# A two-layer attention kernel on one core: in the grouped-query stage the keys are projected once a key head, and the queue copies them a second time

## The chip, the cores and the metric

The kernel runs on one core of a Trainium2 chip. The metric is device time in microseconds (us), lower is better; the result of a set of runs is their median. A core has a matmul engine (TensorE, PE in the profile), a vector engine (VectorE, DVE), a scalar engine (ScalarE, ACT), GpSimd (POOL) and the sync engine, whose queue (SPq) issues all the DMAs here.

## The reference, cut to what matters

Two layers run one after the other on `x`, 8 batches of 256 tokens by 512. The first is a transformer layer: self-attention, cross-attention and an MLP. The second, the subject here, is a grouped-query cross-attention with 32 query heads of 16 numbers and 8 key/value heads, so that 4 query heads share one key head:

```python
q = hidden_state @ Wq + bq                  # 512 -> 512
k = encoder_hidden_state @ Wk + bk          # 512 -> 128 (8 key heads x 16)
v = encoder_hidden_state @ Wv + bv          # 512 -> 128
q = q.reshape(b, l, KVH, GROUPS, HD).transpose(0, 2, 3, 1, 4)
k = k.reshape(b, s, KVH, HD).transpose(0, 2, 1, 3)
scores = jnp.einsum('bkgld,bksd->bkgls', q, k) * scale
scores = scores + encoder_attention_mask[:, :, None, :, :]
attn = jax.nn.softmax(scores, axis=-1)
out = jnp.einsum('bkgls,bksd->bkgld', attn, v)
out = out.transpose(0, 3, 1, 2, 4).reshape(b, l, H)
out = out @ Wo + bo
x = out + hidden_state                      # then a layer norm
```

## The kernel before

Five stages follow each other with a barrier between: `self`, `cross`, `mlp`, `gqa` and a last norm. Only the `gqa` stage has `small` set (heads of 16), and only it is touched. It has 8 batches, 0 to 7. Each engine has its own program; they meet at semaphores.

**Slots and units.** A batch is attended in 32 slots, one query head ("unit") a slot. In slot t PE turns the probabilities of unit t-5 (4 transposes, L574), every fourth slot multiplies four units with the values (16 matmuls, L596; slots 10, 14, 18, 22, 26, 30 and so on), and computes the scores of unit t+1 (2 matmuls, L563). DVE adds the mask to unit t and takes its maximum (L756), takes the reciprocal of the sums of unit t-2 (L747), and copies every other unit's turned probabilities out of PSUM (L765). ACT takes the exponentials of unit t (L473, two halves) and copies the other turned units (L466). POOL scales the probabilities (L421). `head_of` and `LAG`, `SUM_LAG` set these distances.

**Projections of the next batch** are spread over the slots of the batch that is being attended, by `table`: each row has a name, an index, the two slots of its halves and a slot in `part_hi`/`part_lo`. The first batch's projections form a prologue, in table order, before any slot. Each product is done in three passes (high x high, high x low, low x high, L92 to L94). A q or k projection takes 24 matmuls of 256 columns in two halves of 12; ACT then writes `part_hi` (L457) and DVE `part_lo` (L724), which ends in `proj_free`. Before the change k has two such projections (`("k", 0)` in slots 19 and 21, `("k", 1)` in slots 23 and 25): `Wk`, 128 columns wide, is laid out in 512 columns with zeros between, every key head twice, since two query heads with neighbouring numbers lie in different halves of their 32 rows. The values take four halves of 6 matmuls in slots 27, 28, 30 and 31.

**Stacks.** The scores multiply 96 rows at once, three stacked copies of high and low parts. The sync engine builds these stacks with DMAs from `part_hi`/`part_lo` (`stack`, L362): four classes of rows by three parts, 12 DMAs of 64 KB for each of q0, k0, q1 and k1, in this order. A stack waits for its projection (`proj_free`) and, since `q_stack` and `k_stack` hold one batch, for the units of the batch before that still read the same half: q0 and k0 for unit 16, q1 and k1 for all 32. After k1 the same queue loads the mask of the next batch (L348) and its encoder tiles (L343). DVE needs that mask in slot 7 (`MASK_SLOT`, L699), where it negates it.

**Start of the stage.** POOL zeroes the k bias, the k columns of `w_hi` and `w_lo` (L402, L403) and `value` (L404). ACT waits for the weights' zeros, DVE for the values' (`value_zero`) before its first instruction, the copy of `x` to `xn` (L683) that PE transposes. `over_batches` runs batch 0 straight, batches 1 to 6 in a loop of two a turn, and batch 7 straight; batch 7 has no projections beside it.

## Time and profile before

| what | us |
|---|---|
| median of 3 runs (1814.03 to 1819.17) | 1814.65 |
| span of the profiled execution | 1814.4 |
| first instructions of the gqa stage (POOL, the k bias) | at 1254.3 |
| first mask addition of batch 0, of batch 1 | 1289.5, 1350.4 |
| batches 0 to 6, one after the other | 60.9, 59.2, 67.2, 57.9, 65.3, 57.8, 61.8 |
| first mask addition of batch 7 | 1719.6 |
| end of the gqa stage | 1781.9 |

The profiled execution took 1814.4 us, which is also its span; the median of the runs is 0.25 us above it. A batch is counted from its first mask addition on DVE (L756) to that of the next. Batches 3 and 5 begin a new turn of the loop.

### The profile page before, as it was taken

The numbers are of one execution on the slowest core, as the hardware profiler recorded it, in microseconds if no ns is written. First come the engines' busy times: TensorE is split into PE (matmuls) and PEld (weight loads), VectorE is DVE, ScalarE is ACT, GpSimd is POOL, SyncE is SP. The second block draws the span as 40 slices with busy tenths as digits, with TensorE's granted clock in tenths as the row PEclk, the third lists the DMA queues.
The fourth block names the chain that finished last, engine by engine and source line by source line (L and its number), as shares of the span: only waits on it lengthen the run. The fifth ranks groups of instructions, "written<-read, shape, count | busy, mean of one in ns | idle before, by whom it ended". The sixth has DMA issues, their size and how long they took to land. (4 is left out here: it accounts for less than half of the span.)

```text
span 1814.4 us, 37954 instructions
## 1 busy us (share of the span) xinstructions
PE 1545.6 (85%) x11264; PEld 1308.9 (72%) x11264; DVE 1324.9 (73%) x4139; ACT 1084.5 (60%) x3241; POOL 659.6 (36%) x599
## 2 busy tenths in 40 slices
PE   4889999985888888985599999997699889989981
PEld 4677777755777677763499999997678778777861
DVE  4888888865788788884766666655487778777886
ACT  3677676753666666663533333333487778777881
POOL 0444444440444443441000000001266556555673
PEclk9899999986999999997799999998799989989996
DMA  7223222205333233322400000002322222222102
GB/s 251 75 64 78 68 76 67 76 21 175 87 82 81 79 87 86 82 61 66 139 1 1 0 0 0 0 1 78 99 63 63 71 73 55 65 70 78 48 24 105
DMA packets 125327, 122.21 MB, mean 67 GB/s; under 512 B 26208, under 2 KB 105952, under 8 KB 125152
## 3 DMA queue, kind: packets, MB, share of 16 engines
q1 hardware_dynamic: 125152, 120.23, 23.8%
q8 instruction: 67, 1.10, 0.3%
q14 instruction: 108, 0.88, 0.2%
HBM read 40.46 MB, written 4.19 MB: 25 GB/s over the span
## 5 line engine op out<-in xcount | busy, mean ns | idle before, releaser
L421 POOL TENSOR_TENSOR gqa_prob<-gqa_prob,gqa_inv 128x512 f32<-128x512 f32 x256 | 264.3, 1043 | 222.7 <-DVE gqa_inv L747 220.0
L473 ACT ACTIVATE gqa_prob<-gqa_prob,gqa_neg_max 128x256 f32<-128x256 f32 x512 | 254.5, 500 | 49.6 <-DVE gqa_neg_max L756 49.3
L421 POOL TENSOR_TENSOR cross_prob<-cross_prob,cross_inv 128x512 f32<-128x512 f32 x128 | 142.6, 1114 | 244.9 <-DVE cross_inv L747 244.9
L756 DVE CUSTOM_DVE_ANT_0 gqa_prob<-bank,gqa_masks 128x256 f32<-128x256 f32 x512 | 194.4, 417 | 39.3 <-PE bank L563 25.9
L421 POOL TENSOR_TENSOR self_prob<-self_prob,self_inv 128x512 f32<-128x512 f32 x128 | 141.6, 1107 | 216.7 <-DVE self_inv L747 216.7
L952 ACT ACTIVATE mlp_ring<-bank,mlp_b_col 128x256 f32<-128x256 f32 x128 | 60.9, 476 | 208.9 <-DVE mlp_hid_lo L1047 122.7
L473 ACT ACTIVATE self_prob<-self_prob,self_neg_max 128x256 f32<-128x256 f32 x256 | 128.2, 503 | 76.0 <-DVE self_neg_max L756 75.8
L574 PE MATMUL bank<-ident,gqa_prob 128*128 128x128 f32 x1024 | 160.5, 281 | 10.0 <-issue 4.1
L473 ACT ACTIVATE cross_prob<-cross_prob,cross_neg_max 128x256 f32<-128x256 f32 x256 | 127.9, 503 | 51.0 <-DVE cross_neg_max L756 50.6
L563 PE MATMUL bank<-gqa_k_stack,gqa_q_stack 96*128 96x256 f32 x512 | 129.9, 337 | 30.9 <-DVE gqa_neg_max L756 28.6
L92 PE MATMUL bank<-mlp_xt_hi,mlp_w_hi 128*128 128x256 f32 x512 | 145.5, 284 | 8.1 <-DVE mlp_xt_lo L1081 8.1
L93 PE MATMUL bank<-mlp_xt_lo,mlp_w_hi 128*128 128x256 f32 x512 | 145.5, 284 | 0.0
L94 PE MATMUL bank<-mlp_xt_hi,mlp_w_lo 128*128 128x256 f32 x512 | 145.5, 284 | 0.0
L921 POOL TENSOR_TENSOR x<-x,mlp_b_row 128x512 f32 (+1 forms) x16 | 25.0, 1584 | 313.9 <-DVE mlp_xn L1061 288.1
L574 PEld LDWEIGHTS bank<-ident,gqa_prob 128*128 128x128 f32 x1024 | 121.2, 144 | 18.0 <-issue 9.1
L756 DVE CUSTOM_DVE_ANT_0 self_prob<-self_prob,self_offset 128x256 f32<-128x256 f32 x256 | 116.2, 489 | 24.3 <-DVE self_prob L799 24.3
L756 DVE CUSTOM_DVE_ANT_0 cross_prob<-cross_prob,cross_offset 128x256 f32<-128x256 f32 x256 | 113.6, 479 | 25.2 <-DVE cross_prob L799 25.2
L563 PEld LDWEIGHTS bank<-gqa_k_stack,gqa_q_stack 96*128 96x128 f32 x512 | 80.1, 197 | 67.5 <-DVE gqa_neg_max L756 49.1
L92 PE MATMUL bank<-mlp_w_hi,mlp_hid_hi 128*128 128x512 f32 x256 | 101.5, 397 | 21.3 <-DVE mlp_hid_lo L1047 21.3
L765 DVE COPY gqa_prob_t<-bank 128x512 f32<-128x512 f32 x128 | 87.2, 681 | 39.3 <-PE bank L574 39.1
L466 ACT ACTIVATE cross_prob_t<-bank 128x512 f32<-128x512 f32 x128 | 75.3, 588 | 65.2 <-PE bank L574 61.0
L466 ACT ACTIVATE gqa_prob_t<-bank 128x512 f32<-128x512 f32 x128 | 75.3, 589 | 55.9 <-PE bank L574 55.1
(191 smaller groups left out, 5004.1 us busy)
## 6 DMA issues: line engine op xcount, KB each, us to landing
self_k_stack<-self_part_hi SPq DMA_DIRECT2D x128, 64.0 KB, 2.0
self_q_stack<-self_part_hi SPq DMA_DIRECT2D x128, 64.0 KB, 2.0
cross_q_stack<-cross_part_hi SPq DMA_DIRECT2D x128, 64.0 KB, 2.0
cross_k_stack<-cross_part_hi SPq DMA_DIRECT2D x128, 64.0 KB, 2.0
mlp_ring<-in_L_xattn_w SPq DMA_DIRECT2D x32, 256.0 KB, 4.3
gqa_q_stack<-gqa_part_hi SPq DMA_DIRECT2D x128, 64.0 KB, 2.0
gqa_k_stack<-gqa_part_hi SPq DMA_DIRECT2D x128, 64.0 KB, 2.0
x<-in_x SPq DMA_DIRECT2D x8, 512.0 KB, 8.0
```

What stands on the lines that cost most here:

```text
L92: nc.tensor.matmul(out, sh, mh, start=first, stop=False)
L93: nc.tensor.matmul(out, sh, ml, start=False, stop=False)
L94: return nc.tensor.matmul(out, sl, mh, start=False, stop=last)
L421: nc.gpsimd.tensor_tensor(pr, pr, inv[:, u % PROBS, :].rearrange("p (t a) -> p t a", a=1) .broadcast_to([P, TOK, TOKENS]), ALU.mult).then_ ...
L466: nc.scalar.activation(prob_t[:, u % (2 * QUAD), :, :].rearrange("p t n -> p (t n)"), pt_bank[u % 2][:, :], ACT.Copy).then_inc(s.pt_odd if ...
L473: ins = nc.scalar.activation(pr, pr, ACT.Exp, bias=neg_max[:, u % PROBS, h:h + 1], scale=-1.0, accum_out=sums[:, u % PROBS, h:h + 1])
L563: ins = nc.tensor.matmul(score_bank[u % 2][:, t * TOKENS:(t + 1) * TOKENS], q_stack[:, q_group, t * P:(t + 1) * P], k_stack[:, k_group, :] ...
L574: ins = nc.tensor.transpose(pt_bank[u % 2][:, c:c + P], prob[:, u % PROBS, t, kt * P:(kt + 1) * P], ident[:, :])
L756: ins = nc.vector.tensor_tensor_reduce(out=prob[:, t % PROBS, h, :], in0=src, in1=offset[:, buf, h, :], scale=1.0, scalar=BIG, op0=ALU.add ...
L765: nc.vector.tensor_copy(prob_t[:, u % (2 * QUAD), :, :].rearrange("p t n -> p (t n)"), pt_bank[1][:, :]).then_inc(s.pt_odd, 1)
L921: nc.gpsimd.tensor_tensor(tile, tile, b2_row[:, :].rearrange("p (a d) -> p a d", a=1), ALU.add).then_inc(s.x_biased, 1)
L952: nc.scalar.activation(lin[:, n % 2, c], bank[:, c], ACT.Identity, bias=bias)
```

## The change

Keys are now projected once a key head. `Wk` takes 32 columns a key head (16 and 16 zeros), `KW` = 256 columns in all, so k is one projection of 24 matmuls, `("k", 0)`, in slots 19 and 21; `("k", 1)` is gone. The second copy, at the other half of the 32 rows, is made by DMAs: for every class and part one DMA of 32 rows and one of the first 16 rows, to a neighbouring group, 24 DMAs in one run. `k_stack` has two buffers, one for even and one for odd batches, so its stack waits for the batch before the last; it is zeroed by POOL at the start, ahead of `value`. The scores wait for a class of k at units 0, 2, 8 and 10. The values become one projection with two halves of 12 matmuls, in slots 27 and 30, and one addition of the bias.

```diff
-    cols = {"q": 0, "k": D, "o": 2 * D, "v": 3 * D}
-    NC = 3 * D + KVD
+    KW = kv_heads * ROWS if small else D
+    cols = {"q": 0, "k": D, "o": D + KW, "v": 2 * D + KW}
+    NC = 2 * D + KW + KVD
...
-    part_slots = 4 if small else 2
+    part_slots = 3 if small else 2
+    stack_bufs = 2 if small else 1
...
+    k_stack = sb("k_stack", [K, stack_bufs, D // ROWS, TOKENS], F32R)
...
                  ("turn_enc", 0, 12, 12, None), ("turn_enc", 1, 13, 13, None), ("k", 0, 19, 21, 2),
-                 ("k", 1, 23, 25, 3), ("v", 0, 27, 28, None), ("v", 1, 30, 31, None)]
+                 ("v", 0, 27, 30, None)]
...
+            if small and u[0] == "k":
+                passed(sp, s.scores_done, at(prv(prv(p)), NU, NU), s.sp_passed)
+                for r in range(CLASSES):
+                    for part in range(3):
+                        for c in range(2):
+                            rows = ROWS // (c + 1)
+                            src = (part_lo if part == 2 else part_hi)[r * ROWS:r * ROWS + rows, part_slot[u], :, :]
+                            dst = k_stack[part * ROWS + c * HD:(part + 1) * ROWS, p[1] % 2,
+                                          2 * r + c:2 * r + c + 2 * CLASSES + 1:2 * CLASSES, :]
+                            sp.dma_start(dst.bitcast(F32), src.bitcast(F32)).then_inc(s.stacked[u][r], 16)
+                return
...
-            nc.gpsimd.memset(w_hi[:, :, D:2 * D].bitcast(F32), 0.0).then_inc(s.weight_zero, 1)
-            nc.gpsimd.memset(w_lo[:, :, D:2 * D].bitcast(F32), 0.0).then_inc(s.weight_zero, 1)
+            nc.gpsimd.memset(w_hi[:, :, D:D + KW].bitcast(F32), 0.0).then_inc(s.weight_zero, 1)
+            nc.gpsimd.memset(w_lo[:, :, D:D + KW].bitcast(F32), 0.0).then_inc(s.weight_zero, 1)
+            nc.gpsimd.memset(k_stack[:, :, :, :].bitcast(F32), 0.0).then_inc(s.stack_zero, 1)
             nc.gpsimd.memset(value[:, :, :, :, :], 0.0).then_inc(s.value_zero, 1)
...
-                for key in "qk":
-                    pe.wait_ge(s.stacked[(key, u // HALF)][u % CLASSES], at(b, 16 * N_DMA, 16 * N_DMA))
+                for key in "q" if small else "qk":
+                    pe.wait_ge(s.stacked[(key, u // HALF)][u % CLASSES], at(b, 16 * N_DMA[key], 16 * N_DMA[key]))
+            if small and u in (0, 2, 8, 10):
+                pe.wait_ge(s.stacked[("k", 0)][h // REP], at(b, 16 * N_DMA["k"], 16 * N_DMA["k"]))
```

**PE, slots 22 and 23 of a batch in the loop.** Before, in the order of the program (`gqa_prob` turned, values multiplied, scores, and then the first of the 12 matmuls of the first half of `("k", 1)`):

```order
L574 MATMUL bank<-ident,gqa_prob 128x128 x4
L596 MATMUL bank<-gqa_prob_t,gqa_value 32x256 x8
L53 REGISTER_ALU
L563 MATMUL bank<-gqa_k_stack,gqa_q_stack 128x256 x2
L53 REGISTER_ALU
L574 MATMUL bank<-ident,gqa_prob 128x128 x4
L53 REGISTER_ALU
L563 MATMUL bank<-gqa_k_stack,gqa_q_stack 128x256 x2
L53 REGISTER_ALU
L92 MATMUL bank<-gqa_xt_hi,gqa_w_hi 128x256
L93 MATMUL bank<-gqa_xt_lo,gqa_w_hi 128x256
L94 MATMUL bank<-gqa_xt_hi,gqa_w_lo 128x256
```

The same place in the changed kernel (L595, L617 and L584 are the lines of L574, L596 and L563):

```order
L595 MATMUL bank<-ident,gqa_prob 128x128 x4
L617 MATMUL bank<-gqa_prob_t,gqa_value 32x256 x8
L53 REGISTER_ALU
L584 MATMUL bank<-gqa_k_stack,gqa_q_stack 128x256 x2
L53 REGISTER_ALU
L595 MATMUL bank<-ident,gqa_prob 128x128 x4
L53 REGISTER_ALU
L584 MATMUL bank<-gqa_k_stack,gqa_q_stack 128x256 x2
L595 MATMUL bank<-ident,gqa_prob 128x128 x4
L53 REGISTER_ALU
L584 MATMUL bank<-gqa_k_stack,gqa_q_stack 128x256 x2
```

The 12 matmuls that stood behind the scores of slot 23 are gone, as are the 12 of slot 25; PE goes from one slot's scores straight to the next slot's transposes.

**SP, the end of a stacking round (the first one, written out).** Before, behind the last DMA of q1, come the DMAs of k1, then the mask and the encoder tiles of the next batch:

```order
L362 DMA gqa_q_stack<-gqa_part_hi 32x2x256
L362 DMA gqa_k_stack<-gqa_part_hi 32x2x256 x2
L362 DMA gqa_k_stack<-gqa_part_lo 32x2x256
L362 DMA gqa_k_stack<-gqa_part_hi 32x2x256 x2
L362 DMA gqa_k_stack<-gqa_part_lo 32x2x256
L362 DMA gqa_k_stack<-gqa_part_hi 32x2x256 x2
L362 DMA gqa_k_stack<-gqa_part_lo 32x2x256
L362 DMA gqa_k_stack<-gqa_part_hi 32x2x256 x2
L362 DMA gqa_k_stack<-gqa_part_lo 32x2x256
L348 DMA gqa_masks<-in_mask_Bx1xSxS_ff 128x2x256
L343 DMA gqa_xn<-in_ctx 128x512 x2
```

In the changed kernel the last two of the 24 DMAs of k stand ahead of q1, and behind q1 comes the mask:

```order
L364 DMA gqa_k_stack<-gqa_part_lo 32x2x256
L364 DMA gqa_k_stack<-gqa_part_lo 16x2x256
L374 DMA gqa_q_stack<-gqa_part_hi 32x2x256
L374 DMA gqa_q_stack<-gqa_part_lo 32x2x256
L374 DMA gqa_q_stack<-gqa_part_hi 32x2x256 x2
L374 DMA gqa_q_stack<-gqa_part_lo 32x2x256
L374 DMA gqa_q_stack<-gqa_part_hi 32x2x256 x2
L374 DMA gqa_q_stack<-gqa_part_lo 32x2x256
L374 DMA gqa_q_stack<-gqa_part_hi 32x2x256 x2
L374 DMA gqa_q_stack<-gqa_part_lo 32x2x256
L374 DMA gqa_q_stack<-gqa_part_hi 32x2x256
L349 DMA gqa_masks<-in_mask_Bx1xSxS_ff 128x2x256
```

The round has 48 stack DMAs as before, but 12 of them moved from behind the last wait of the batch (q1's) to ahead of it, and 12 of the 24 for k are now half as high.

## Rows read from the trace of the kernel before

**Rows 1.** The page: busy time by engine, and the landing time of a k stack DMA.
```profile
PE 1545.6 (85%) x11264; PEld 1308.9 (72%) x11264; DVE 1324.9 (73%) x4139; ACT 1084.5 (60%) x3241; POOL 659.6 (36%) x599
...
gqa_k_stack<-gqa_part_hi SPq DMA_DIRECT2D x128, 64.0 KB, 2.0
```

**Rows 2.** Busy time by window: units 23-26 and 27-31 of batch 5, 23-26 of batch 7.
```profile
core 0: us, PE busy (x) PEld busy (x) DVE busy (x) ACT busy (x) POOL busy (x), PEclk, DMA share, GB/s
1643.54:1650.31 6.77, 6.77 (x67) 6.02 (x65) 5.71 (x25) 6.12 (x21) 4.12 (x4) 1.00 0.29 73
1650.31:1657.74 7.43, 7.43 (x75) 6.68 (x73) 5.94 (x29) 6.51 (x23) 5.16 (x5) 1.00 0.24 61
1754.78:1760.28 5.50, 4.58 (x44) 3.25 (x42) 4.73 (x23) 5.30 (x21) 4.14 (x5) 1.00 0.00 0
```

**Rows 3.** Timeline of PE: 12 matmuls of a k half, and the next row.
```profile
1580.68 0.28 PE L92 MATMUL bank<-gqa_xt_hi,gqa_w_hi 128*128 128x256 f32 x1
...
1582.00 0.28 PE L94 MATMUL bank<-gqa_xt_hi,gqa_w_lo 128*128 128x256 f32 x1
1582.12 0.60 PE L574 MATMUL bank<-ident,gqa_prob 128*128 128x128 f32 x4
```

**Rows 4.** Timeline of SPq: the starts of k0, q1, k1 and the mask, batch 4.
```profile
1520.57 1.24 SPq L362 DMA_DIRECT2D gqa_k_stack<-gqa_part_hi  x2
...
1532.31 0.59 SPq L362 DMA_DIRECT2D gqa_q_stack<-gqa_part_hi  x1
...
1540.86 1.24 SPq L362 DMA_DIRECT2D gqa_k_stack<-gqa_part_hi  x2
...
1548.77 0.39 SPq L348 DMA_DIRECT2D gqa_masks<-in_mask_Bx1xSxS_ff  x1
```

**Rows 5.** Waits of DVE for the mask: all, and batches 0, 2, 4, 6.
```profile
DVE gqa_masks L699 <- DMA gqa_masks<-in_mask_Bx1xSxS_ff: 17.9, 5, 8.1
1308.93 0.43 DVE L699 TENSOR_SCALAR gqa_masks<-gqa_masks 128x512 f32<-128x512 f32 x1 [8.13 <-DMA gqa_masks<-in_mask_Bx1xSxS_ff]
1427.01 0.43 DVE L699 TENSOR_SCALAR gqa_masks<-gqa_masks 128x512 f32<-128x512 f32 x1 [3.74 <-DMA gqa_masks<-in_mask_Bx1xSxS_ff]
1552.00 0.43 DVE L699 TENSOR_SCALAR gqa_masks<-gqa_masks 128x512 f32<-128x512 f32 x1 [2.11 <-DMA gqa_masks<-in_mask_Bx1xSxS_ff]
1675.44 0.43 DVE L699 TENSOR_SCALAR gqa_masks<-gqa_masks 128x512 f32<-128x512 f32 x1 [2.48 <-DMA gqa_masks<-in_mask_Bx1xSxS_ff]
```

**Rows 6.** Start of the stage: POOL's zeroing, and DVE's first instruction.
```profile
1254.34 1.80 POOL L402 MEMSET gqa_w_hi<- 128x2048 f32 x1
...
1257.82 1.38 POOL L404 MEMSET gqa_value<- 128x1536 f32 x1
1259.23 0.76 DVE L683 COPY gqa_xn<-x 128x512 f32<-128x512 f32 x2 [5.76 <-POOL gqa_value L404]
```

**Rows 7.** SPq in the prologue: the first k DMA, and batch 1's mask.
```profile
1282.83 1.22 SPq L362 DMA_DIRECT2D gqa_k_stack<-gqa_part_hi  x2
...
1305.86 0.59 SPq L348 DMA_DIRECT2D gqa_masks<-in_mask_Bx1xSxS_ff  x1
```

**Rows 8.** Timeline of SPq: four tiny DMAs, and two slow ones of a stack.
```profile
1257.71 1.84 SPq L336 DMA_DIRECT2D gqa_k_bias<-in_L_xattn_bk  x4
...
1593.53 2.13 SPq L362 DMA_DIRECT2D gqa_q_stack<-gqa_part_hi  x2
```

**Rows 9.** PE after batch 2's wait: the 12 matmuls of a q half.
```profile
1429.10 0.41 PE L92 MATMUL bank<-gqa_xt_hi,gqa_w_hi 128*128 128x256 f32 x1
...
1431.66 0.71 PE L574 MATMUL bank<-ident,gqa_prob 128*128 128x128 f32 x4
```

**Rows 10.** Window after batch 2's wait: us, PE busy (x), granted clock, DMA share, GB/s.
```profile
1429.59:1433.59 4.00, 4.00 (x33) 0.71 0.02 4
```

**Rows 11.** DVE at the head of a loop turn, batch 5.
```profile
1599.99 0.42 DVE L756 CUSTOM_DVE_ANT_0 gqa_prob<-bank,gqa_masks 128x256 f32<-128x256 f32 x1 [5.39 <-issue]
```

More of the change, by code:

```diff
@@ L182, in attention_stage @@
     xt_hi, xt_lo = sb("xt_hi", [P, KT, TOKENS], F32R), sb("xt_lo", [P, KT, TOKENS], F32R)
-    part_slots = 4 if small else 2
+    part_slots = 3 if small else 2
+    stack_bufs = 2 if small else 1
     part_hi, part_lo = (sb(n, [P, part_slots, 2, TOKENS], F32R) for n in ("part_hi", "part_lo"))
-    q_stack, k_stack = (sb(n, [K, D // ROWS, TOKENS], F32R) for n in ("q_stack", "k_stack"))
+    q_stack = sb("q_stack", [K, D // ROWS, TOKENS], F32R)
+    k_stack = sb("k_stack", [K, stack_bufs, D // ROWS, TOKENS], F32R)
     value = sb("value", [P, 2, TOK, kv_heads, 3 * HD]) if small else sb("value", [P, 2, TOK, D])
@@ L214, in attention_stage @@
         turned pt_even pt_odd pv_done ctx_high ctx_split out_done x_biased out_added stats_done
-        sp_passed dve_passed""", w_in=w_in, enc_loaded=enc_loaded, stacked=stacked)
+        stack_zero sp_passed dve_passed""", w_in=w_in, enc_loaded=enc_loaded, stacked=stacked)
     if small:
@@ L249, in attention_stage @@
                     for u in parts})
-    N_DMA = 3
+    N_DMA = {"q": 3, "k": 6 if small else 3}
     N_CONST = 7 if small else 4
@@ L292, in attention_stage @@
             for k in range(KT):
-                views = [part[:, k, D:2 * D].rearrange("p (g c) -> p g c", g=kv_heads) for part in (w_hi, w_lo)]
-                for c in (0, 3 * HD):
-                    chunks.append((k_w[k * P:(k + 1) * P, :], views[0][:, :, c:c + HD], views[1][:, :, c:c + HD], None))
+                views = [part[:, k, D:D + KW].rearrange("p (g c) -> p g c", g=kv_heads) for part in (w_hi, w_lo)]
+                chunks.append((k_w[k * P:(k + 1) * P, :], views[0][:, :, 0:HD], views[1][:, :, 0:HD], None))
         else:
@@ L316, in _ @@
             sp.wait_ge(s.k_bias_zero, 1)
-            for half in range(2):
-                for c in (0, 3 * HD):
-                    small_in.append((k_bias[64 * half + c:64 * half + c + HD, :],
-                                     k_b.rearrange("(j g d) -> g d j", g=2, d=HD)[half]))
+            for r in range(CLASSES):
+                small_in.append((k_bias[ROWS * r:ROWS * r + HD, 0:KW // P],
+                                 k_b.rearrange("(m r d) -> r d m", r=CLASSES, d=HD)[r]))
         else:
@@ L353, in stack @@
             passed(sp, s.proj_free, at(p, NP, index[u] + 1), s.sp_passed)
+            if small and u[0] == "k":
+                passed(sp, s.scores_done, at(prv(prv(p)), NU, NU), s.sp_passed)
+                for r in range(CLASSES):
+                    for part in range(3):
[6 more added lines that the diff above has]
+                return
             passed(sp, s.scores_done, at(prv(p), NU, (u[1] + 1) * HALF), s.sp_passed)
-            stack_of = q_stack if u[0] == "q" else k_stack
+            stack_of = q_stack[:, :, :] if u[0] == "q" else k_stack[:, 0, :, :]
             for r in range(CLASSES):
@@ L378, in step @@
                 load_chunks(sp, chunks, ring, s, chunk_end[key_order[1]], None)
+                if small:
+                    sp.wait_ge(s.stack_zero, 1)
                 for u in order:
@@ L451, in high @@
             for r in range(CLASSES):
-                wait(act, s.stacked[v][r], at(p if index[v] < index[u] else prv(p), 16 * N_DMA, 16 * N_DMA))
+                wait(act, s.stacked[v][r], at(p if index[v] < index[u] else prv(p), 16 * N_DMA[v[0]], 16 * N_DMA[v[0]]))
             bias = q_bias if u[0] == "q" else k_bias
@@ L538, in project_use @@
                     pe.wait_ge(s.w_split, chunk_end[u[0]])
-            if u[0] == "v":
+            if small and u[0] == "v":
+                for k in range(KT):
+                    rows = xt_hi[:, k, half * P:(half + 1) * P], xt_lo[:, k, half * P:(half + 1) * P]
+                    ins = passes(nc, bank[:, half * KVD:(half + 1) * KVD], rows, w_part("v", k, 0, KVD), k == 0, k == KT - 1)
+            elif u[0] == "v":
                 for k in range(half * KT // 2, (half + 1) * KT // 2):
@@ L563, in scores @@
                 ins = nc.tensor.matmul(score_bank[u % 2][:, t * TOKENS:(t + 1) * TOKENS],
-                                       q_stack[:, q_group, t * P:(t + 1) * P], k_stack[:, k_group, :],
+                                       q_stack[:, q_group, t * P:(t + 1) * P], k_stack[:, b[1] % stack_bufs, k_group, :],
                                        start=True, stop=True)
@@ L707, in low @@
                 if small:
-                    ins = nc.vector.tensor_tensor(value[:, p[1] % 2, u[1], :, HD:2 * HD],
-                                                  bank[:, 0:KVD].rearrange("p (h d) -> p h d", d=HD),
-                                                  v_bias[:, :].rearrange("p (h d) -> p h d", d=HD), ALU.add)
+                    ins = nc.vector.tensor_tensor(value[:, p[1] % 2, :, :, HD:2 * HD],
+                                                  bank[:, 0:TOK * KVD].rearrange("p (t h d) -> p t h d", t=TOK, d=HD),
+                                                  v_bias[:, :].rearrange("p (a h d) -> p a h d", a=1, d=HD)
+                                                  .broadcast_to([P, TOK, kv_heads, HD]), ALU.add)
                 else:
```

## The prediction

> **What bounds the kernel now.** I read the page first. PE is busy for 85% of the span and nothing else is near it, but busy time of pipelined matmuls overlaps itself, so the page says only where to look [rows 1]. The change touches nothing before 1254 us and nothing after the gqa stage, so I then cut that stage into batches and looked at windows whose edges are DVE's mask additions. In batch 5, for units 23 to 26, PE is busy for all of 6.77 us, ACT for 6.12 and DVE for 5.71; for units 27 to 31 PE is busy for all of 7.43 us. Batch 7 has the same attention work in units 23 to 26 and no projections: it takes 5.50 us, ACT is busy for 5.30 of them, DVE for 4.73, PE for 4.58 [rows 2]. So from slot 19 to the end of a batch PE sets the pace, and with the projections taken away ACT does, with DVE close behind.
>
> The second limit shows in the waits. DVE waits for the next batch's mask in five batches, 17.9 us in all: 8.13 in batch 0, 3.74, 2.11 and 2.48 in batches 2, 4 and 6, and by subtraction 1.44 in one more, batch 1 [rows 5]. The queue shows why: in batch 4 q1's DMAs start at 1532.31, when the last scores of the batch before are done, and the mask is issued at 1548.77, behind 24 stack DMAs, 16.5 us later [rows 4]. Batches 3 and 5 begin a loop turn with some 5.4 us in which DVE waits for no other engine [rows 11], and the mask is there in time. In batch 0 the mask is issued at 1305.86 behind all 48 DMAs of the prologue [rows 7], and DVE has it at 1308.9.
>
> **1. k is projected once.** Each batch that has a next one loses 24 matmuls of 256 columns. Twelve take 1582.12 - 1580.68 = 1.44 us from the first to the next instruction [rows 3], so PE loses 2.88 us a batch, seven times: 20.2 us if nothing else came forward. Something does. Units 23 to 26 cannot go below what ACT or DVE takes. If they fall to batch 7's pace the gain is 6.77 - 5.50 = 1.27 us. If ACT, which had slack in the PE-bound slots before, lets the units run ahead, the next floor is DVE's 4.73 us and the gain 2.04 us [rows 2]. I take the middle, 1.7, since ACT can be at most two units behind (DVE's reciprocal of unit t-2 waits for it) but starts the stretch without arrears. Over batches 0 to 6: **-11.9 us**, between -8.9 and -14.3; -20.2 if PE's whole time came back. ACT and DVE also lose two evacuations each a batch; these lie inside the same floors. In the prologue the missing half lies ahead of the wait for the mask of batch 0 and is worth nothing (step 4).
>
> **2. Values in two halves.** PE's work in units 27 to 31 stays the same 24 matmuls, in two lumps instead of four; DVE has one addition less. PE is busy without a gap there [rows 2], so where within it the matmuls stand costs nothing. If that cover were gone, a lump of 12 against ACT's pace would leave some 0.6 us a batch, 4 us in all; that goes to the range.
>
> **3. The mask comes sooner.** k's 24 DMAs now start when k is projected and q1's 12 wait for the last scores behind them. Before, 24 issues take 16.2 us (from 1532.31 to the mask at 1548.77, less 0.3) and k0's start is 1520.57 [rows 4]. After: 1520.57 + 16.2 = 1536.8 is the end of k's run; the last scores come 1.7 us sooner than before, at 1530.6; so q1 starts 6.2 us after them instead of at once, needs 8.1 us, and the mask is issued at 14.3 instead of 16.5 us after them: 2.2 us sooner. What is queued behind k's run is q1, then mask and encoder tiles. Who waits for q1 is PE at unit 16 and ACT in slot 12, when it overwrites the part; both are 20 us or more behind the last scores, so q1's end at 14.3 plus 2.0 to land [rows 1] is covered. PE's waits for k are covered too: class 0, 1, 2 and 3 land at 6, 10, 14 and 18 us after k's start (1520.57), and the scores of units 0, 2, 8 and 10 come at about 11, 14, 25 and 28. The waits of 1.44, 3.74, 2.11 and 2.48 us shrink by 1.4, 2.2, 2.1 and 2.2: **-7.9 us**; bounds -9.7 (all gone) and -5 (each issue a little slower). After a long wait the granted clock falls: in batch 2 a window has 0.71 of full speed [rows 10], which is a mixture of the two levels of 1.2 and 2.4 GHz, and 12 matmuls take 2.56 us instead of 1.44 [rows 9, 3]. Batch 6 does the same. With waits of at most 1.5 us I count one of the two as saved: **-1.1 us** (0 to -2.2).
>
> The price of the half-sized DMAs is open. A row says that a 64 KB DMA lands after 2.0 us [rows 1], and the queue spends 0.64 us on each whether it runs into others or not [rows 4]; 12 of k's 24 have half the rows now. I price them like whole ones. If an issue cost by its bytes, the 12 would save 12 x 0.32 = 3.8 us a run, all waits for the mask would be gone (1.8 us more) and batch 0 would win 3.8: -21.3 in place of the -15.7 below. A rule of the Trainium skill (DMA: Bandwidth & Descriptors, Measured) speaks against this part: "Transfers under 64 KB are descriptor-dominated", which is to say that a half-sized one is no bargain. By that page the sum stays at the flat price, -15.7.
>
> **4. The start of the stage.** POOL zeroes 8192 numbers a partition of `k_stack` ahead of `value`, for which DVE waits with its first copy, the head of the prologue's chain. A zeroing of 2048 takes 1.80 us and one of 1536 takes 1.38, DVE begins when the last is done [rows 6]: 0.83 ns a number and 0.1 us fixed. So `k_stack` costs 0.1 + 6.8 = 6.9 us, and the two weight tiles fall from 1.80 to 0.95 each, -1.7. DVE starts 5.2 us later, and so do the projections up to k0's first stack DMA. From there to the mask there are 36 DMAs, 12 + 12 + 12 before and 24 + 12 now: the mask is as far behind as before (23.0 us) [rows 7], so batch 0's long wait ends 5.2 us later. Scores that begin 5.6 us later, because k's class 0 takes six DMAs, are hidden by that wait of 8.13 us. **+5.2 us**. Below: with the small DMAs at the 0.46 us of the tiny ones [rows 8], 12 x 0.18 = 2.2 us come back, +3.0. Above: strided or twice as dear a zeroing, +12.
>
> **Sum**: -11.9 - 7.9 - 1.1 + 5.2 = **-15.7 us** on the profiled execution's 1814.4, so 1798.7; the median of the runs is 0.25 above the profiled execution, so 1799.0.
>
> **Rivals.**
> *Hidden anyway* (0.14). The freed PE time falls to ACT and the values' lumps: units 23 to 26 give 1.27 each, but the lumps of step 2 take 0.6 and the units behind wait for ACT, so 0.1 us a batch is left. For it: ACT is busy for 6.51 of 7.43 us in the units behind [rows 2]. Against it: PE has no gap there. Then -0.7 - 7.9 + 5.2 = -3.4: 1811, the same within what can be told.
> *The clock falls in the lightened slots* (0.08). PE would be busy for some 4.6 of 5 us in units 23 to 26; if it fell to the lower level there once a batch at 1.1 us [rows 9], seven times 1.1 = 7.7 goes back: -8.0, 1807. Against it: batch 7 ran these units at a granted clock of 1.00 with PE busy for 4.58 of 5.50 us [rows 2].
> *The queue becomes the bound* (0.06; slower). If each of the 12 small DMAs holds the queue for as long as the two slow ones, 2.13 / 2 = 1.07 us [rows 8], a k run grows by 5.2 us. Then the mask is 3.0 us later than before in batches 1, 2, 4 and 6 (+12), batches 3 and 5 lose 1.3 each beyond some 3.9 of slack, and batch 0 ends 10.4 later: -11.9 + 12 + 2.6 + 10.4 = +13, 1828. Slower by over 0.3% begins at about 1.0 us a small DMA. Against it: tiny DMAs of 16 rows take 0.46 [rows 8].
>
> **How the numbers follow.** A measurement of this kernel can tell about 0.3%, 5.4 us. The forecast has 0.68, the three rivals 0.28, and 0.04 is for what I don't see, half of it slower. Faster: 0.68 + half of the clock rival (0.04) + 0.02 = 0.74. Slower: 0.06 + 0.02 = 0.08. Same: 0.18. The forecast's own range: most with DVE's floor, all mask waits and both clock falls gone and +3.0 at the start, -14.3 - 9.7 - 2.2 + 3.0 = -23, or -29 with PE's whole time; least -8.9 - 5 + 5.2 = -8.7; so 1786 to 1806. Reaching to the rivals at 1807 and 1811 it is 1786 to 1812, which leaves out the slower ones and the far tails.
>
> **What the changed profile would show.** Step 1: units 23 to 26 of batches 0 to 6 take 4.7 to 5.5 us, and PE has gaps there. Step 2: units 27 to 31 still 7.4. Step 3: 24 k DMAs in about 16 us, the mask 14 us after the last scores, waits at the mask's negation under 1.5 us in batches 1 to 6. Step 4: a zeroing of 6.9 us, DVE's first copy at about 1264.4, and the mask wait of batch 0 ending at about 1314. I am wrong if units 27 to 31 grow by what 23 to 26 lose, if small DMAs issue at another price than 0.64 us, or if the first batch is bound by something other than the mask.

## The result, and the profile after

The changed kernel took 1800.74 us (median of 4 runs, 1797.44 to 1803.7), the kernel before 1814.34 beside it (4 runs, 1811.52 to 1819.17): a ratio of 0.9924, 95% interval 0.9904 to 0.9945, or -13.6 us. The forecast was 1799.0, -15.7. The profiled execution of the changed kernel took 1803.7 us, its span is 1801.9. In every run that shows both, the time is some 1.8 us above the span, so the 1814.4 of the kernel before is a span and not, as I wrote, also the time; the forecast of the difference doesn't use it. One execution of the kernel before, beside four of the experiments, took 3725.78 us and stands in no ratio.

I read the page first. PE has lost 192 matmuls and 21 us of busy time. The second line is from the table of DMA issues: a k stack DMA of 32 KB lands after the same 2.0 us as one of 64 KB.

```profile
PE 1525.0 (85%) x11072; PEld 1285.6 (71%) x11072; DVE 1315.5 (73%) x4111; ACT 1080.0 (60%) x3221; POOL 664.6 (37%) x600
...
gqa_k_stack<-gqa_part_hi SPq DMA_DIRECT2D x64, 32.0 KB, 2.0
```

Then the windows of batch 6 that answer to [rows 2] (units 23 to 26, then 27 to 31; busy time of each engine with its instructions, granted clock, DMA share, GB/s):

```profile
1693.62:1698.98 5.36, 4.55 (x44) 3.22 (x41) 4.72 (x23) 4.91 (x18) 3.66 (x4) 1.00 0.24 60
1698.98:1707.29 8.31, 8.31 (x79) 7.15 (x76) 6.11 (x30) 6.99 (x26) 5.57 (x6) 1.00 0.28 69
```

Units 23 to 26 are shorter, 5.36 us where [rows 2] have 6.77, and PE has gaps in them. Units 27 to 31 are longer, 8.31 us where they took 7.43, and PE has no gap in them, as before.

The timeline of the queue in batch 4, which answers to [rows 4], with the scores of unit 31 of the batch before (PE) between:

```profile
1517.32 2.51 SPq L364 DMA_DIRECT2D gqa_k_stack<-gqa_part_hi  x4
1519.86 1.23 SPq L364 DMA_DIRECT2D gqa_k_stack<-gqa_part_lo  x2
1521.14 2.51 SPq L364 DMA_DIRECT2D gqa_k_stack<-gqa_part_hi  x4
...
1534.01 0.60 SPq L374 DMA_DIRECT2D gqa_q_stack<-gqa_part_hi  x1
...
1541.94 1.26 SPq L349 DMA_DIRECT2D gqa_masks<-in_mask_Bx1xSxS_ff  x1
```
```profile
1527.20 0.50 PE L584 MATMUL bank<-gqa_k_stack,gqa_q_stack 96*128 96x256 f32 x2
```

The 24 DMAs of k take 16.7 us, 1.1 of it in one DMA that held the queue for 1.7 us instead of 0.6. The first six, three small and three whole, take 3.8 us (1517.32 to 1521.14): a small one costs the queue the same 0.64 us. The mask is issued 14.2 us after the end of the last scores (1527.70).

What DVE waits for the mask, and the wait of batch 0, which answer to [rows 5]:

```profile
DVE gqa_masks L720 <- DMA gqa_masks<-in_mask_Bx1xSxS_ff: 5.8, 2, 5.5
...
1315.40 0.43 DVE L720 TENSOR_SCALAR gqa_masks<-gqa_masks 128x512 f32<-128x512 f32 x1 [5.46 <-DMA gqa_masks<-in_mask_Bx1xSxS_ff]
```

Of five waits (17.9 us) two are left: batch 0's and one of 0.3. Batch 0 has new ones ahead of it: PE stands at the scores for the k stack, whose classes now take six DMAs each, twice and for 6.8 us in all (4.12 and 2.65), where it was once and for 0.8. They lie ahead of the wait for the mask and eat into it, which is the main reason why that fell from 8.13 to 5.46 us.

```profile
1294.45 1.19 PE L584 MATMUL bank<-gqa_k_stack,gqa_q_stack 96*128 96x256 f32 x4 [4.12 <-DMA gqa_k_stack<-gqa_part_lo]
```

The start of the stage, which answers to [rows 6], on POOL and DVE:

```profile
1255.64 0.95 POOL L416 MEMSET gqa_w_hi<- 128x1024 f32 x1
...
1257.41 6.92 POOL L418 MEMSET gqa_k_stack<- 96x8192 f32 x1
1264.28 1.37 POOL L419 MEMSET gqa_value<- 128x1536 f32 x1
```
```profile
1265.69 0.76 DVE L704 COPY gqa_xn<-x 128x512 f32<-128x512 f32 x2 [10.90 <-POOL gqa_value L419]
```

The stage begins at 1255.6 in this execution (POOL's first instruction) and at 1254.3 in that of before; earlier stages differ by that much from run to run, so I count from there. DVE starts 10.1 us in, where it was 4.9. This ledger cuts the stage at DVE's mask additions, from its start to batch 7. Its differences add up to -13.6 before rounding, as the medians do; the two spans differ by 12.5 only, since this stage started 1.3 us later and the rest took 0.2 less:

| stretch (from DVE's mask additions) | before | after | difference | forecast |
|---|---|---|---|---|
| stage start to unit 8 of batch 0 | 55.0 | 60.2 | +5.2 | +5.2 |
| units 0 to 7 of batches 1 to 6 | 102.8 | 95.3 | -7.6 | -7.9 |
| units 8 to 18, batches 0 to 6 | 149.0 | 147.2 | -1.8 | -1.1 |
| units 19 to 22, batches 0 to 6 | 47.5 | 47.5 | 0 | 0 |
| units 23 to 26, batches 0 to 6 | 47.4 | 37.5 | -9.9 | -11.9 |
| units 27 to 31, batches 0, 1, 3, 5, 6 | 37.7 | 41.5 | +3.8 | 0 |
| units 27 to 31 and the loop turn, batches 2, 4 | 25.9 | 22.6 | -3.4 | 0 |

The last row holds something that the forecast did not have. The gap on DVE at the head of a loop turn, 5.39 us in [rows 11] and ended by nothing that the trace shows, is now 3 us:

```profile
1591.35 0.42 DVE L778 CUSTOM_DVE_ANT_0 gqa_prob<-bank,gqa_masks 128x256 f32<-128x256 f32 x1 [3.07 <-PE bank L595]
```

### The profile page after: what moved, and what is told of

Same layout as the page of the kernel before. It is cut to its first block and busy times, and to the rows that moved or that the text cites. A ratio compares the mean times of both kernels' runs of the same rounds, so it can differ in the third digit from the quotient of the medians.

```text
span 1801.9 us, 37454 instructions
## 1 busy us (share of the span) xinstructions
PE 1525.0 (85%) x11072; PEld 1285.6 (71%) x11072; DVE 1315.5 (73%) x4111; ACT 1080.0 (60%) x3221; POOL 664.6 (37%) x600
## 5 line engine op out<-in xcount | busy, mean ns | idle before, releaser
L595 PE MATMUL bank<-ident,gqa_prob 128*128 128x128 f32 x1024 | 158.8, 279 | 14.4 <-DVE gqa_prob_t L787 8.1
L584 PE MATMUL bank<-gqa_k_stack,gqa_q_stack 96*128 96x256 f32 x512 | 129.1, 335 | 30.3 <-DVE gqa_neg_max L778 23.5
L595 PEld LDWEIGHTS bank<-ident,gqa_prob 128*128 128x128 f32 x1024 | 119.8, 143 | 25.1 <-issue 13.1
L584 PEld LDWEIGHTS bank<-gqa_k_stack,gqa_q_stack 96*128 96x128 f32 x512 | 79.4, 196 | 68.6 <-DVE gqa_neg_max L778 40.0
```

The lines of the kernel that those rows point to most:

```text
L584: ins = nc.tensor.matmul(score_bank[u % 2][:, t * TOKENS:(t + 1) * TOKENS], q_stack[:, q_group, t * P:(t + 1) * P], k_stack[:, b[1] % stac ...
L595: ins = nc.tensor.transpose(pt_bank[u % 2][:, c:c + P], prob[:, u % PROBS, t, kt * P:(kt + 1) * P], ident[:, :])
```

## The experiments

"Against the changed kernel" compares medians with its 1800.74; every ratio is to the kernel before, run beside it. The kernel before stood at 1812.39 to 1814.53 beside the experiments and at 1814.34 beside the changed kernel, and single runs of one kernel lie up to 13 us apart, so differences of 2 or 3 us between medians are not to be told from noise. Where a number is of a stretch, it is from the one profiled execution.

### The values' halves

Both of these are the changed kernel with one thing moved. The first goes back to four quarters in slots 27, 28, 30 and 31 (`e_v4`). The second keeps two halves but puts the second half in slot 31 (`e_v31`), which is this edit:

```diff
-                  ("v", 0, 27, 30, None)]
+                  ("v", 0, 27, 31, None)]
```

> Changed kernel, but the one value projection runs in four quarters of 6 matmuls in slots 27, 28, 30 and 31, as before the change. Theory (a quarter was moved): units 27 to 31 grew from 7.4 to 8.3 us because the 6 matmuls that stood behind the scores of slot 31, and so beside the light first slots of the next batch, now stand in slot 30 where PE has no gap; undone, about 0.65 us come back in each of 7 batches, 4.5 us in all, 1796. Rival (the freed slots leave ACT or DVE in arrears): units 27 to 31 stay at 8.3 us and the time at 1800 to 1801.

Measured: 1797.17 us, ratio 0.9908 (0.9884 to 0.9932), -3.6. The interval overlaps that of the changed kernel (0.9904 to 0.9945), so the median alone shows no gain; the windows below do.

> Changed kernel, with the value projection in two halves of 12 matmuls in slots 27 and 31 in place of 27 and 30. Theory (position counts, not the lump): the second half stands behind the last scores of the batch, units 27 to 31 lose 1.3 us against the changed kernel, of which the next batch's first units give 0.5 to 1.0 back: 1794 to 1799. Rival (two lumps cost by their unevenness): as slow as the changed kernel or slower, 1800 or more.

Measured: 1793.23 us, ratio 0.9887 (0.9861 to 0.9912), -7.5. The windows of units 27 to 31, batch 1 of each (first the four quarters, then 27 and 31):

```profile
1396.31:1403.74 7.43, 7.43 (x75) 6.68 (x73) 5.75 (x28) 6.87 (x25) 5.61 (x6) 1.00 0.30 75
```
```profile
1397.84:1404.79 6.95, 6.95 (x69) 6.06 (x67) 5.75 (x28) 6.89 (x25) 5.18 (x6) 1.00 0.32 79
```

PE is without a gap in all of them, and the 24 matmuls of the values lie inside the stretch in all of them, in the kernel before too. So the work is the same; the row counts (79, 75, 69) differ by the transposes and scores for the next batch that PE has already reached. What differs is what stands ahead of the transposes of slot 31, for which ACT and then DVE wait. Of PE, ACT and DVE in the changed kernel, batch 1:

```profile
1410.36 0.62 PE L595 MATMUL bank<-ident,gqa_prob 128*128 128x128 f32 x4
1411.01 0.60 ACT L481 ACTIVATE gqa_prob_t<-bank 128x512 f32<-128x512 f32 x1 [1.19 <-PE bank L595]
1411.92 0.42 DVE L792 TENSOR_TENSOR gqa_ctx_lo<-bank,gqa_ctx_hi 128x256 fp32r<-128x256 f32 x1 [0.94 <-ACT gqa_ctx_hi L495]
1412.34 0.42 DVE L778 CUSTOM_DVE_ANT_0 gqa_prob<-bank,gqa_masks 128x256 f32<-128x256 f32 x1
```

and of PE and DVE with the second half in slot 31:

```profile
1402.83 0.60 PE L595 MATMUL bank<-ident,gqa_prob 128*128 128x128 f32 x4
1403.50 0.22 PE L92 MATMUL bank<-gqa_w_hi,gqa_xt_hi 128*128 128x128 f32 x1
1404.79 0.42 DVE L778 CUSTOM_DVE_ANT_0 gqa_prob<-bank,gqa_masks 128x256 f32<-128x256 f32 x1
```

The stretch ends with DVE's mask addition for the next batch, 1.96 to 1.99 us after these transposes begin, in batches 1, 3 and 5 of this kernel, the changed one, the four quarters, the kernel before and the counter-test below. Matmuls in slot 30 stand ahead of the transposes and push the end out; those in slot 31 stand behind them and run while ACT and DVE finish. So my theory was right that the place counts, and wrong in why: the quarter did not run outside the stretch. With more in slot 31 the units end sooner and the waits for the mask come back (14.1 us in five with quarters, 13.9 with halves), which is why less than the whole difference is won.

The counter-test moves the quarters in the kernel before: that of slot 28 to slot 27 and that of slot 31 to slot 30, which gives the changed kernel's two halves.

```diff
-                 ("k", 1, 23, 25, 3), ("v", 0, 27, 28, None), ("v", 1, 30, 31, None)]
+                 ("k", 1, 23, 25, 3), ("v", 0, 27, 27, None), ("v", 1, 30, 30, None)]
```

> The kernel before, with the values' quarters put in slots 27, 27, 30 and 30 in place of 27, 28, 30 and 31, so that PE's work is the same and only the quarter of slot 31 (and that of 28) moves. Theory (the quarter in slot 31 ran behind the batch's last scores, beside the next batch's head, where PE has gaps; moved into slot 30 it is on the path): units 27 to 31 grow from 7.43 to about 8.2, +0.65 to +0.85 us a batch over 7, 1818 to 1820. Rival (PE's work is the same wherever it stands, as the prediction had it): 7.4 us and 1814; what the changed kernel shows there would then come from something else, such as the order of the encoder's work.

Measured: 1817.6 us (12 runs) against 1814.53, ratio 1.0023 (1.0008 to 1.0038). The median is 3.1 us up. The same window of batch 1:

```profile
1399.28:1407.54 8.26, 8.26 (x79) 7.14 (x76) 6.16 (x31) 6.64 (x23) 5.12 (x5) 1.00 0.23 58
```

79 rows and 8.26 us, as in the changed kernel, so the lengthening comes from moving the quarters and not from anything else in the change. Units 27 to 31 cost 5.8 us more over seven batches. Units 0 to 7 of batches 1 to 6 give 3.7 of it back, with the waits for the mask there unchanged (9.8 us for 9.7), presumably since PE starts the next batch less behind, which no run shows by itself; so the time is a little under the range I gave.

### The second product by itself

In the kernel before, 22 of the 24 matmuls of k1's projection are left out; k1's keys are wrong.

```diff
+                if small and u == ("k", 1):
+                    ins = nc.tensor.matmul(bank[:, half * TOKENS:(half + 1) * TOKENS], w_part("k", 0, c, c + P)[0],
+                                           xt_hi[:, 0, :], start=True, stop=True)
```

> The kernel before, with 22 of the 24 matmuls of k1's projection left out (one of 12 stays in each half, so k1's parts are wrong); all DMAs, evacuations and zeroings stay. It isolates what the second product cost on PE. Theory (in units 23 to 26 the attention work of ACT and DVE is the floor): these units go from 6.78 to about 5.4 us, -1.4 a batch over 7 batches = -9.8, and the prologue's missing matmuls are hidden by the wait for the mask: about 1804. Rival (PE's whole time comes back, as ACT and DVE make it up behind): 22 x 0.12 = 2.6 us a batch, -18.5, about 1796.

Measured: 1812.62 us (12 runs) against 1814.53, ratio 0.9989 (0.9974 to 1.0004): no difference that can be told. Units 23 to 26 and 27 to 31 of batch 1:

```profile
1397.06:1403.48 6.42, 5.74 (x54) 4.52 (x52) 5.52 (x26) 5.96 (x21) 4.12 (x4) 1.00 0.33 84
1403.48:1410.44 6.96, 6.63 (x65) 5.64 (x64) 5.74 (x30) 6.49 (x25) 5.12 (x5) 1.00 0.23 59
```

Both expectations missed, by 8 us and more. PE has gaps, so it is not the pace any more, but ACT is busy for 5.96 of 6.42 us: it still evacuates a k1. The two stretches give 0.36 and 0.47, 0.83 us a batch, and the time gives less than that: the waits for the mask take part of it, as the next run shows more clearly. It shortens the evacuations as well, to 16 of 256 columns.

```diff
-                ins = nc.scalar.activation(part_hi[:, slot, m, :], bank[:, m * TOKENS:(m + 1) * TOKENS], ACT.Identity,
+                ins = nc.scalar.activation(part_hi[:, slot, m, 0:w], bank[:, m * TOKENS:m * TOKENS + w], ACT.Identity,
```

> The run that left 22 of 24 matmuls of k1's product out, with its four evacuations cut from 256 to 16 columns too in all batches but the prologue's (k1's stack then holds old data). Theory (in units 23 to 26 ACT is the floor, and the two evacuations of 0.46 us on it are the 1.06 us by which 6.42 stood above 5.36): units 23 to 26 take about 5.7 us or less, with two short operations of some 0.2 us left on ACT. Rival (something else held them at 6.4, such as DVE's evacuations behind ACT's or the DMAs of k1): 6.2 us or more. The whole time stays within 4 us of that run's either way, as the wait for the mask takes what the units give in batches 0, 1, 2, 4 and 6.

Measured: 1810.22 us (4 runs) against 1813.61, ratio 0.9982 (0.9962 to 1.0001). Batch 1 again:

```profile
1392.86:1398.38 5.52, 4.84 (x46) 3.62 (x44) 5.02 (x26) 5.05 (x19) 3.82 (x4) 1.00 0.33 84
```

5.52 us, as the theory had it: the evacuations on ACT (and the two on DVE) were what held 6.42. And still the time has hardly moved. The units are faster and the queue is not, so DVE's waits for the mask grow; the line of the waits in this kernel, to be read against the 17.9 of [rows 5]:

```profile
DVE gqa_masks L704 <- DMA gqa_masks<-in_mask_Bx1xSxS_ff: 22.7, 5, 8.3
```

4.8 us more, and the units 8 to 18 behind those waits take 4.2 more: their granted clock is 0.82 to 0.92 in batches 0, 1, 2, 4, 6 and 7, where in the kernel before it was under 1.00 in batches 0, 2 and 6 alone.

### The mask's place in the queue

The mask's issue goes ahead of the last 12 stack DMAs, once in the changed kernel (ahead of q1's) and once in the kernel before (ahead of k1's); both have this edit.

```diff
+                if small and attend:
+                    stack(order[-1], b)
...
-                for u in order:
+                for u in order[:-1] if small else order:
...
+            if small:
+                stack(order[-1], b)
```

> Changed kernel, with the next batch's mask and q1's 12 stack DMAs swapped on the queue: the mask goes first. In the profile of the changed kernel DVE waits for a mask only in batch 0, 5.5 us. Theory: that wait goes and nothing takes its place, 1795 to 1796; batches 1 to 6 keep their lengths. Rival: in batch 0 the late k classes and the late encoder tiles bind next, 2 us or less come back, 1799.

Measured: 1789.07 us (5 runs), ratio 0.9863 (0.9837 to 0.989), -11.7. DVE waits for no mask at all, and batch 0 takes 51.7 us where it took 60.4. That is twice what the theory gave: besides the wait of 5.46 us, the granted clock in batch 0's units 8 to 18 rises from 0.84 to 1.00 (1.5 us), units 0 to 7 of batches 1 to 6 take 2.8 less, and part of the difference is the scatter named above. The rival's mechanism is in the trace too: PE still waits 7.1 us for the k stack in batch 0, and nothing covers it now.

> The kernel before, with the mask's issue moved ahead of the last unit's 12 stack DMAs (k1's), some 7.7 us sooner in the queue, and nothing else changed. Theory (mask waits are a price of the queue's order, 17.9 us in batches 0, 1, 2, 4 and 6): all of them go, batch 0 loses its 8.1 unless something else is late next, so -16 to -19 us, about 1796, and the clock falls in batches 2 and 6 are gone too; that would be about as much as the whole change brought, with no product taken away. Rival (the mask only trades places with k1's stack, whose landing the scores of the next batch then wait for): -10 us or less, 1804 or more, with PE waiting at the scores on the k stack in batch 0.

Measured: 1796.24 us against 1814.53, ratio 0.9901 (0.9874 to 0.9928), -18.3. The waits that are left:

```profile
DVE gqa_masks L703 <- DMA gqa_masks<-in_mask_Bx1xSxS_ff: 0.5, 1, 0.5
```

The theory stands: the waits were the price of the order, and k1's stack, now last, is not waited for in their place; PE's one wait for the k stack is 0.8 us, as in the kernel before. This edit alone brings as much as the whole change, if not more. With the mask first in both, the change is worth 1796.24 - 1789.07 = 7.2 us by the medians, but the intervals of the two ratios overlap.

### The zeroing of the k stack

First it was only moved behind the zeroing of `value`.

```diff
-            nc.gpsimd.memset(k_stack[:, :, :, :].bitcast(F32), 0.0).then_inc(s.stack_zero, 1)
             nc.gpsimd.memset(value[:, :, :, :, :], 0.0).then_inc(s.value_zero, 1)
+            nc.gpsimd.memset(k_stack[:, :, :, :].bitcast(F32), 0.0).then_inc(s.stack_zero, 1)
```

> Changed kernel, with the zeroing of the key stack behind that of the values. Theory (the whole prologue hangs on DVE's first copy): the copy begins 6.9 us sooner and all of batch 0 follows, 1794. Rival (weights or their splitting bind next): 5 us or less come back, 1796 or more; if the zeroing was hidden anyway, 1800 to 1801.

Measured: 1802.49 us, ratio 0.9932 (0.991 to 0.9954): nothing. The trace says why, on POOL and on DVE:

```profile
1258.78 6.92 POOL L419 MEMSET gqa_k_stack<- 96x8192 f32 x1
```
```profile
1258.87 7.11 DVE L704 COPY gqa_xn<-x 128x512 f32<-128x512 f32 x1 [4.04 <-POOL gqa_value L418]
```

DVE's copy begins 0.09 us after POOL's zeroing and ends 0.3 us after it: 7.11 us for a copy that takes 0.42. My theory, that the copy and all behind it come 6.9 us sooner, fell: it began that much sooner and ended no sooner. A new one was tried: the zeroing waits for the two copies.

```diff
+            pool.wait_ge(s.normed, TOK)
+            nc.gpsimd.memset(k_stack[:, :, :, :].bitcast(F32), 0.0).then_inc(s.stack_zero, 1)
```

> The changed kernel with the zeroing of k_stack moved behind value's and held back until DVE has made its two copies of the first token block. Theory (DVE's copy is what the zeroing blocks, 7.1 us instead of 0.42, and the other work of DVE at the head of the chain is not): the first stack DMA and with it batch 0's long wait for the mask come 5 to 7 us sooner, -5 to -7 against the changed kernel, about 1794.5. Rival (DVE's next operations, the evacuations of the turned tokens, are blocked or slowed by the zeroing in the same way, or the k stack's DMAs then wait for the zeroing): no more than -2, 1799 or above.

Measured: 1792.44 us (4 runs), ratio 0.9881 (0.9867 to 0.9895), -8.3. The first mask addition comes 6.2 us sooner in the stage than in the changed kernel, as the theory had it; the median gives a little more than its 5 to 7. The zeroing takes its 6.93 us beside DVE's work on the weights, whose operations keep their 0.69 us each. (Later DVE waits 2.98 us for POOL's work on the q bias, which stands behind the zeroing; what that costs was not tested.) Of POOL, then of DVE:

```profile
1256.62 6.93 POOL L420 MEMSET gqa_k_stack<- 96x8192 f32 x1 [0.85 <-DVE gqa_xn L705]
```
```profile
1255.80 0.76 DVE L705 COPY gqa_xn<-x 128x512 f32<-128x512 f32 x2 [4.04 <-POOL gqa_value L418]
...
1258.41 1.37 DVE L131 SCALAR_TENSOR_TENSOR gqa_w_lo<-gqa_prob_t,gqa_w_hi 128x512 fp32r<-128x512 f32 x2 [0.64 <-ACT gqa_w_hi L124]
```

Last, the zeroing stays in its place and is halved.

```diff
-            nc.gpsimd.memset(k_stack[:, :, :, :].bitcast(F32), 0.0).then_inc(s.stack_zero, 1)
+            nc.gpsimd.memset(k_stack[:, :, 1:2 * CLASSES * 2:2, :].bitcast(F32), 0.0).then_inc(s.stack_zero, 1)
```

> The changed kernel with the zeroing in its old place, ahead of value's, but only of the groups that the DMAs never fill, 4096 numbers a partition in place of 8192, strided. Theory (0.83 ns a number and all of it at the head of batch 0's chain, stride or none): 3.5 us for the zeroing, -3.4 against the changed kernel, about 1797. Rival (batch 0 is bound by something other than the start of the stage, so that the zeroing lies beside it): the batch gets as much longer as its start comes sooner, 1800 to 1801.

Measured: 1798.96 us, ratio 0.9908 (0.989 to 0.9926), -1.8. Its four runs lie at 1793.55 and at 1798.7 to 1799.4, and the profiled one is the 1793.55. The zeroing takes 3.51 us in it and DVE's first copy comes 3.4 us sooner in the stage, as expected, but the first mask addition comes 6.3 us sooner than in the changed kernel. Most of the rest is the granted clock while PE makes k's product in the prologue (the columns are those of the windows above; first this kernel, then the changed one):

```profile
1273.30:1280.50 7.20, 5.58 (x47) 5.37 (x47) 3.10 (x10) 3.16 (x9) 0.00 (x0) 1.00 0.35 90
```
```profile
1279.60:1289.20 9.60, 7.94 (x44) 7.74 (x44) 3.15 (x10) 3.18 (x10) 0.00 (x0) 0.64 0.27 68
```

The same work took 7.2 us at a granted clock of 1.00 (2.4 GHz) and 9.6 at 0.64, a mixture of 1.2 and 2.4 GHz. It isn't the zeroing that decides this: the kernels with four quarters and with slot 31, whose prologue is the changed kernel's up to there, took 7.22 us at 1.00 and 9.58 at 0.64, and the kernel before 9.58 at 0.64. So a part of what the runs scatter by may lie in this one stretch, and the 3.4 us of the zeroing is neither confirmed nor refuted by the median.

### The gap at the loop turn

The changed kernel with DVE's instructions brought back to their old number: k's evacuations on DVE in halves, the values' addition in two.

```diff
+                for c in range(0, TOKENS, n):
+                    ins = nc.vector.scalar_tensor_tensor(out=part_lo[:, slot, m, c:c + n],
```

> The changed kernel with three more instructions a batch on DVE and no other work: each of k's two evacuations there in two halves of 128 columns, the values' addition in two. That gives DVE the number of instructions that it had before. It asks why the gap on DVE at the two loop turns, before the first mask addition of batches 3 and 5, is 2.95 to 3.3 us in every kernel with the change and 5.2 to 5.7 in every one without. Theory (DVE's number of instructions in the loop body sets it): the gap is back at about 5.4 us twice, and about +3 to +5 us in all. Rival (another engine's or queue's program does): the gap stays at about 3, and the time is within 3 us of the changed kernel's 1800.7, with about +0.2 us a batch for the added instructions at most.

Measured: 1801.56 us, ratio 0.9927 (0.99 to 0.9954). The gaps are 3.22 and 3.14 us; this is that of batch 3:

```profile
1472.74 0.42 DVE L781 CUSTOM_DVE_ANT_0 gqa_prob<-bank,gqa_masks 128x256 f32<-128x256 f32 x1 [3.22 <-PE bank L595]
```

The theory falls: DVE's number of instructions does not set the gap. Nor does the place of the values (5.64 and 5.43 us in the kernel before with the quarter moved), nor do the matmuls of k1 (5.22, 5.23). One rival was not tested: the fetching of instructions. The queues that load them are at work in the gaps; this is the kernel before, in the 5.4 us ahead of batch 5 (queue: packets, MB, share of 16 engines):

```profile
q14 instruction: 3, 0.02, 1.8%
q8 instruction: 1, 0.02, 1.4%
```

Ahead of batch 4, which begins no turn, the same stretch has none. The gaps ahead of batches 3 and 5 have 4 such packets each there, and 3 and 4 in the changed kernel. That they hold the engines up, and why it would be less in the changed kernel, is not shown. The cause stays open.

### All three together

The changed kernel with the values in 27 and 31, the mask first, and the zeroing halved and waiting for the copies.

```diff
-                  ("v", 0, 27, 30, None)]
+                  ("v", 0, 27, 31, None)]
...
+                if small and attend:
+                    stack(order[-1], b)
...
+            pool.wait_ge(s.normed, TOK)
+            nc.gpsimd.memset(k_stack[:, :, 1:2 * CLASSES * 2:2, :].bitcast(F32), 0.0).then_inc(s.stack_zero, 1)
```

> The changed kernel with three edits together: the values' halves in slots 27 and 31, the mask issued ahead of q1's stack, and the zeroing cut to the groups that no DMA fills (4096 numbers a partition in place of 8192) and moved behind the copies of the first token block, for which it waits. Theory (the three act at different places, so they add): -7.5 for the halves and -11.7 for the mask, as each measured alone against the changed kernel, and -3 to -6 for the zeroing: 1774 to 1781. Rival (they share one path: with the mask ahead, the next thing late in batch 0 is the k stack or q1's stack, which takes back what the zeroing gives): 1782 or more.

Measured: 1773.32 us (5 runs, 1771.88 to 1775.18) against 1814.53, ratio 0.9777 (0.975 to 0.9805); -27.4 against the changed kernel. The parts measured alone are -7.5, -11.7 and -8.3 (the zeroing that waits), together -27.5: they add, within the scatter of a few us. The sum is close but not clean, since here the zeroing is halved as well. The time is just under the range that I gave, in which the zeroing had 3 to 6. PE's waits for the k stack in batch 0 (7.1 us) are left in this kernel too.

## Why the forecast held, and where it did not

The time came out 1.7 us above the forecast. That it came so close is luck in part: in the ledger the values' halves cost 5.5 us that the sum had at nothing, and the two loop turns gave 5.0 that it did not have. The steps tell more than the total.

**Step 2, values in two halves, is the term that was wrong**: 0 in the sum, with 0.6 a batch "if that cover were gone". It measured +0.84 a batch without a turn (0.5 in batch 0), and +5.8 over seven in the counter-test, of which the next batches' first units gave 3.7 back; the whole edit cost 3.1 by the medians (0.08 to 0.38%). What failed is the step from "PE is busy without a gap" to "where within it the matmuls stand costs nothing". PE had no gap, but the stretch does not end with PE's last matmul: it ends 2.0 us after the transposes of slot 31 begin, by way of ACT and DVE. The last quarter stood behind those transposes and was moved ahead of them.

**Step 1, k projected once**: right in kind, -9.9 for -11.9. Units 23 to 26 fell to 5.36 us, 1.41 a batch: near ACT's end of the bounds (1.27), not in the middle (1.7). The step also passed too lightly over the evacuations. They lay inside the floor of batch 7, as I wrote, but they were two fifths of the gain: over units 23 to 31 of batch 1 PE's product alone gave 0.83 us (14.21 to 13.38), the product and its evacuations 1.42 (to 12.79), and only without the evacuations did units 23 to 26 come down to 5.5. None of this reached the time by itself (-3.4 us with both gone, and the interval of the ratio reaches 1.0001): it needed step 3.

**Step 3, the mask sooner**: -7.9 and -1.1 forecast, -7.6 and -1.8 measured. The sum had one of the two falls of the clock as saved; both went, as units 8 to 18 of batches 2 and 6 took 22.4 and 22.5 us at a granted clock of 0.92 and now 21.3 at 1.00. The queue went as worked out, the mask 14.2 us behind the last scores for 14.3. The waits shrank by more than written (one of 0.3 us is left in batches 1 to 6), and batches 3 and 5 gave 2.1 us back in their first units. The -7.6 also holds what the values' move gives back in these units, which the ledger can't separate, so its closeness to -7.9 is not all the queue's. The flat price of the small DMAs was right: 0.64 us of queue and 2.0 to land at 32 KB as at 64. The Trainium skill (DMA: Bandwidth & Descriptors, Measured) has transfers under 64 KB as descriptor-dominated, from loads out of HBM issued by GpSimd. The trace agrees as far as two sizes go, for DMAs between SBUF tiles issued by the sync engine.

**Step 4, the start of the stage**: +5.2 forecast, +5.2 measured at unit 8 of batch 0, with 6.92 us for the zeroing and DVE's first copy 5.2 us later in the stage (10.1 for 4.9). That the clock did not blur this is chance: both profiled executions made k's first product at a granted clock of 0.64. PE's later scores were hidden by the wait for the mask, as the step said. That this cost could be had back is shown by the run that waits (-8.3), and that the obvious way fails was not foreseen.

**Not in the sum**: the two loop turns, 2.3 to 2.7 us shorter each, whose cause is open. The ledger's -3.4 for batches 2 and 4 is some -5.0 for the turns and +1.7 for the values.

**The rivals.** *Hidden anyway* had the lumps eat all of step 1. The lumps did take 0.84 of 1.41 a batch, more than the 0.6 that it priced, so its outcome was there in part, by another mechanism (what stands ahead of slot 31's transposes, not the size of the lump). It fell short since the next batch's first units give much of that back, 3.7 of 5.8 us in the counter-test. *The clock falls in the lightened slots* did not happen: 1.00 in them, with PE busy for 4.55 of 5.36 us. *The queue becomes the bound* did not happen: a small DMA takes 0.64 us, not the 1.0 at which it begins. But the queue was the bound in a way that no rival had: k1's product and evacuations taken away without the queue's relief gave nothing that could be told, while the mask's relief without step 1 gave 18.3 us. Step 1 pays only with step 3; the queue's order pays by itself.

## What to carry to other kernels

When an engine sets the pace in one part of a loop body and a transfer ends a wait in another, a saving on the engine is handed to the wait: look at what is queued ahead of that transfer first, since reordering it may be worth more than the arithmetic. A stretch in which an engine has no gap can be rearranged for nothing only if no work moves ahead of what the other engines wait for; ask which instruction ends the stretch, and what stands in front of it. And an initialisation that is moved off the path must be kept off the neighbouring engine too.

## What the runs showed of the hardware

- A zeroing on POOL held up a copy on DVE from SBUF to SBUF (128x512 f32) that began 0.09 us after it: the copy took 7.11 us instead of 0.42 and ended 0.3 us after the zeroing. The operations on `w_lo` (fp32r from two SBUF tiles) ran beside the same zeroing in their usual 0.69 us. The Trainium skill (SBUF — State Buffer, SBUF: two separate sides) has this as a lock on a port pair that the two engines share, "an exclusive lock, not a bandwidth split", for which such a copy asks, while an operation with two SBUF inputs meets it only against a GpSimd operation that reads SBUF. The trace agrees for both: the zeroing reads nothing.
- The granted clock in one and the same stretch of the prologue was 1.00 in one execution and 0.64 in another, between kernels with the same instructions up to its end, 2.4 us apart over 7.2 us of work.
- The gap on DVE at a loop turn was 5.2 to 5.7 us in the five kernels without the change that were profiled and about 3 (2.95 to 3.34) in the kernels with it.
